# Where a decoder kernel's row scales are computed on VectorE: twelve single operations dealt out over two lead-in stretches

### What is the reference?

```python
def _layernorm(x, axis=-1, eps=1e-05):
    m = jnp.mean(x, axis=axis, keepdims=True)
    v = jnp.var(x, axis=axis, keepdims=True)
    return (x - m) / jnp.sqrt(v + eps)
...
x = x + _L0_attn_ref(_layernorm(x, axis=-1), ...)     # causal self attention, 16 heads of 8, with rotary embedding
x = x + _L0_xattn_ref(_layernorm(x, axis=-1), ctx_1024, ...)  # "wide" cross attention, 16 heads of 64, 77 keys
x = x + _L0_ffn_ref(_layernorm(x, axis=-1), ...)
x = x + _L1_attn_ref(_layernorm(x, axis=-1), ...)
x = x + _L1_xattn_ref(_layernorm(x, axis=-1), ctx_1024, ...)
x = x + _L1_ffn_ref(_layernorm(x, axis=-1), ...)
```

### What was edited?

Self attention takes the statistics of batches 4 to 15 in iteration 1, right behind `normalise`, together with operations 0 to 2 of their chain; operations 3 to 6 go into iteration 1 and 7 to 11 into iteration 2, each behind one `top` or `rest`. The chain of the wide stage's batches 0 to 7 is dealt out three operations an iteration over iterations 13 to 16, behind the three `top`s. The chain of its batches 8 to 15 goes one operation behind each of the eight key copies of the lead, and one in each of iterations 0 to 3. Waits for the last operation (`scale_made`) stand ahead of the first use.

```diff
--- before.py
+++ after.py
@@ -790,15 +790,35 @@
                     dve.scalar_tensor_tensor(out=p2[:, g, :, :], in0=pT[v % 2][:, :, :], scalar=PSCALE, in1=p1[:, g, :, :],
                                              op0=ALU.mult, op1=ALU.subtract).then_inc(s.ptc, 1)
 
+            def scale(t, i):
+
+                if t == 1 and i in (1, 3, 4, 5):
+                    scale_op(dve, m, "first", 4, B, (1, 3, 4, 5).index(i) + 3)
+                if t == 2 and i < 5:
+                    scale_op(dve, m, "first", 4, B, i + 7)
+                if B // 2 + 5 <= t < B // 2 + 9 and i % 2 == 1:
+                    scale_op(dve, m, "wide", 0, B // 2, 3 * (t - B // 2 - 5) + i // 2)
+
             for t in range(N):
+                if t == 4:
+                    scale_made(dve, m, "first", 4)
+                if t == B // 2 + 5:
+                    stats_done(dve, m, "self", B // 2)
                 if valid(t):
                     wait(dve, s.xt, t - 1)
                     normalise(dve, m, xn[:, t % 2, :], t).then_inc(s.xn, 1)
+                if t == 1:
+                    first_stats(dve, m, 4, B)
+                    scale_ops(dve, m, "first", 4, B, 0, 3)
                 top(t - 2, 3)
+                scale(t, 0)
                 rest(t - 2, 0)
                 top(t - 1, 0)
+                scale(t, 1)
                 rest(t - 2, 1)
+                scale(t, 2)
                 top(t - 1, 1)
+                scale(t, 3)
                 if valid(t - 3):
                     wait(dve, s.pv, 4 * (t - 2))
                     wait(dve, s.nrm, t - 3)
@@ -820,20 +840,13 @@
                         dve.tensor_copy(m.wT[:, n // 2, 4 * (n % 2):4 * (n % 2) + 4, :], turn_bank(n)).then_inc(s.turn_kept, 1)
                     clip_step(dve, m, 2)
                 rest(t - 2, 2)
+                scale(t, 4)
                 top(t - 1, 2)
+                scale(t, 5)
                 rest(t - 2, 3)
-                if t == 1:
-                    first_stats(dve, m, 4, B)
-                if 2 <= t < 4:
-                    for step in range(2):
-                        scale_step(dve, m, 4, B, 2 * (t - 2) + step)
                 if valid(t - 5):
                     wait(dve, s.res, t - 4)
                     row_stats(dve, m, "self", t - 5)
-                if B // 2 + 5 <= t < B // 2 + 5 + SCALE_STEPS:
-                    if t == B // 2 + 5:
-                        stats_done(dve, m, "self", B // 2)
-                    scale_step(dve, m, 0, B // 2, t - B // 2 - 5)
             dve.wait_ge(s.turn_kept, 3)
             stats_done(dve, m, "self", B)
 
@@ -1413,6 +1426,7 @@
 
             for r in range(4):
                 if r == 2:
+                    scale_made(dve, m, "wide", 0)
                     normalise(dve, m, xn[:, 0, :], 0).then_inc(s.xn, 1)
                     normalise(dve, m, xn[:, 1, :], 1).then_inc(s.xn, 1)
                 to, come = folded(r, 1)
@@ -1428,22 +1442,21 @@
                 keep_keys(dve, n)
                 if n < 10:
                     slot_step(dve, m, n // 2 + 1)
-                else:
-                    scale_step(dve, m, B // 2, B, n // 2 - 5)
+                scale_op(dve, m, "wide", B // 2, B, n // 2)
             for t in range(TAIL):
                 nk = H + 4 * t
                 more_k = nk < H * B // GB
                 if t >= 2:
                     add(t - 2)
                     stats(t - 2)
-                if t == 1:
-                    scale_step(dve, m, B // 2, B, 3)
                 top(t, 0)
                 if t == 9:
                     stats_done(dve, m, "wide", 8)
                 if t >= 9:
                     scale_ops(dve, m, "lin", 0, 8, 4 * (t - 9), 4 * (t - 8))
                 top(t, 1)
+                if t < 4:
+                    scale_op(dve, m, "wide", B // 2, B, 8 + t)
                 total(t, 0)
                 if more_k:
                     keep_keys(dve, nk)
@@ -1454,6 +1467,8 @@
                 total(t, 2)
                 if more_k:
                     keep_keys(dve, nk + 2)
+                if t == 6:
+                    scale_made(dve, m, "wide", B // 2)
                 rows(t + 2)
                 if more_k:
                     keep_keys(dve, nk + 3)
```

### What did one profiled run look like?

How to read it: one execution, slowest core, us unless ns; L and a number is a source line. 1 busy time by engine, 2 the same in 40 slices (tenths; PEclk the granted TensorE clock), 3 DMA queues, 4 the chain that set the end, 5 groups by cost and what they waited for, 6 DMA issues and landing times. The chain is left out here.

```text
span 684.8 us, 14254 instructions
## 1 busy us (share of the span) xinstructions
PE 631.6 (92%) x4394; PEld 455.6 (67%) x4394; DVE 460.2 (67%) x1263; ACT 441.0 (64%) x1471; POOL 227.6 (33%) x394
## 2 busy tenths in 40 slices
PE   3889999979899999999967999998799989999998
PEld 1667677656466666767744788776466647776688
DVE  3788888978565665769988898898488811122133
ACT  1679999874566665669754999998277764333400
POOL 2325545420131322224655777773032200000000
PEclk9999999999999999999998999999599999999999
DMA  5500000001374755541200000000200001102002
GB/s 150 158 1 2 2 1 1 2 2 34 81 177 104 175 135 136 136 98 40 76 1 1 2 2 1 2 2 2 92 2 1 2 15 32 32 31 60 17 0 62
DMA packets 56240, 32.06 MB, mean 47 GB/s; under 512 B 2290, under 2 KB 54507, under 8 KB 56171
## 3 DMA queue, kind: packets, MB, share of 16 engines
q1 hardware_dynamic: 55451, 30.69, 17.5%
q10 hardware_dynamic: 720, 0.52, 0.3%
HBM read 20.07 MB, written 11.14 MB: 46 GB/s over the span
## 5 line engine op out<-in xcount | busy, mean ns | idle before, releaser
L1595 POOL TENSOR_TENSOR wide_prob<-wide_prob,wide_rec 128x385 f32<-128x385 f32 (+1 forms) x48 | 42.4, 884 | 127.3 <-DVE wide_rec L1392 127.3
L2204 DVE TENSOR_TENSOR eo<-ex_pE,b 64x512 f32 (+1 forms) x32 | 22.0, 689 | 90.3 <-PE ex_pE L2171 90.1
L877 ACT ACTIVATE self_prob<-self_pS,self_mx 128x128 f32<-128x128 f32 x256 | 73.6, 384 | 12.6 <-DVE self_mx L783 10.9
L2187 ACT ACTIVATE ex_hT<-ex_pH,ex_b 128x512 f32<-128x512 f32 x64 | 42.0, 687 | 57.9 <-DVE ex_b L2197 41.4
L1652 ACT ACTIVATE wide_prob<-bank,wide_mx 128x77 f32<-128x77 f32 x256 | 60.9, 354 | 15.3 <-DVE wide_mx L1385 15.3
L600 ACT ACTIVATE cross_prob<-bank,cross_mx 128x77 f32<-128x77 f32 x256 | 62.9, 349 | 4.4 <-DVE cross_mx L524 4.2
L2171 PEld LDWEIGHTS ex_pE<-w,ex_hT 128*128 128x128 f32 x512 | 58.3, 192 | 3.3 <-issue 3.3
L2171 PE MATMUL ex_pE<-w,ex_hT 128*128 128x128 f32 x512 | 58.3, 275 | 0.0
L2160 PE MATMUL ex_pH<-slotsT,w 128*128 (+1 forms) x128 | 56.2, 593 | 1.1 <-DVE slotsT L2060 1.1
L783 DVE TENSOR_REDUCE self_mx<-self_pS 128x4 f32<-128x512 f32 x64 | 43.8, 685 | 17.8 <-PE self_pS L686 17.7
L531 DVE SCALAR_TENSOR_TENSOR cross_p<-bank,cross_p 77x512 f16<-77x512 f32 x64 | 43.6, 682 | 9.5 <-ACT cross_p L607 9.3
(11 more groups left out here) (251 smaller groups left out, 1584.7 us busy)
## 6 DMA issues: line engine op xcount, KB each, us to landing
wide_mixed<-wide_mixed_hbm SPq DMA_DIRECT2D x16, 576.0 KB, 4.3
wide_mixed_hbm<-wide_made SPq DMA_DIRECT2D x10, 512.0 KB
w<-in_L_ffn_w_dram SPq DMA_DIRECT2D x16, 256.0 KB, 2.9
wide_mixed_hbm<-wide_made SPq DMA_DIRECT2D x6, 384.0 KB
x<-in_x_dram SPq DMA_DIRECT2D x4, 256.0 KB, 3.4
out_dram<-cb_res SPq DMA_DIRECT2D x4, 256.0 KB, 2.3
wide_mixed_hbm<-wide_made SPq DMA_DIRECT2D x6, 128.0 KB
wide_mixed_hbm<-wide_made SPq DMA_DIRECT2D x7, 104.0 KB
```

The lines of the kernel that those rows point to most:

```text
L877: ins = act.activation(prob[:, g, i, :], SC(v)[:, i, :], ACT.Exp, bias=mx[:, g, i:i + 1])
```

### How fast was the old version?

| what | value |
|---|---|
| median of 3 runs | 685.4 us (684.16 to 686.34) |
| profiled execution, own time / span | 686.64 us / 684.8 us |
| busy in the span: PE, DVE, ACT, POOL | 631.6, 460.2, 441.0, 227.6 us |
| self attention, 25.0 to 35.5 us: PE busy, DVE busy, granted clock | 9.04 us, 7.79 us, 0.84 |
| 35.5 to 45.5 us | 9.32 us, 7.77 us, 0.83 |
| 45.5 to 53.0 us | 7.47 us, 6.90 us, 1.00 |
| 53.0 to 60.5 us | 7.50 us, 6.44 us, 1.00 |
| 113.0 to 121.0 us | 7.84 us, 7.06 us, 1.00 |
| 121.0 to 129.8 us | 7.67 us, 8.06 us, 1.00 |

### Did it help?

Faster: a run takes 0.66% less time than it did.

With the change the kernel takes 681.76 us (median of 20 runs, 677.47 to 685.47) against 685.86 us before (20 runs, 683.53 to 690.14): a ratio of 0.9934 with a 95% interval of 0.9909 to 0.9958, 0.7% faster. The wide spread follows TensorE's mean granted clock: the nine executions of the change between 677.5 and 679.7 us have 0.980 to 0.985, the eleven between 681.4 and 685.5 us 0.970 to 0.977.

The account below looks back on a forecast made before the run. TensorE was taken to set self attention's pace, except where it waits for VectorE's normalised rows. Gains of 5.5 us early, about 1 in iterations 13 to 16 and perhaps 0.5 in the lead, together 7, turn 685.4 into 678.5 us (675.0 to 682.8).

Parts of the forecast that it names:

- The statistics fit the gap: Self attention: 2.41 us of statistics, plus about 1.4 us of operations, fit VectorE's 4.50 us wait for first scores.
- The rival way to end slower: Last rows land late, statistics hold first maxima some 2 us, dealt-out operations delay maxima: about 687 us; chance of slower 0.04.
- The intervals lose more than their waits, by the clock: Self attention, iterations 2 to 4: first two intervals lose 3.01 and 2.42 us, beyond their waits, through slower matmuls after pauses.
- Dealing out the wide stage's chain returns 1 us in iterations 13 to 16: Self attention: aggregate and chain stretch two intervals by about 2 us; with VectorE nearly full, dealing out returns about 1 us.
- The wide lead gives 0.5 us: Lead of the wide stage: its last key copy comes earlier, giving perhaps 0.5 us.
- The gain reaches the end: Later stages are chained to self attention, so the 7 us gain should reach the kernel's end, at about 678.5 us.

### Why was the prediction right, and where it was not?

**The main cause.** The kernel is faster because TensorE no longer waits for VectorE's normalised rows at the starts of iterations 2, 3 and 4 of self attention (an iteration takes in one batch). Before, it waited 2.40, 1.32 and 0.64 us there, and its clock was granted 0.84 and 0.83 in the two iterations in between; with the change the waits are 0.42 us and nothing, the clock stays at 1.00, and from the start of iteration 2 to that of iteration 5 it is 22.76 us in place of 28.05. With this early part alone the kernel took 679.21 us on one chip and 677.22 us on another (685.63 and 686.38 before); with the late part alone it took 686.02 us against 685.63. So the early part is the whole gain.

**The statistics fit the gap: right.** The forecast put the statistics, the aggregate and two small operations into the 4.50 us ahead of the first maxima. They ended 0.65 us before the scores came, no transfer was waited for, and the first maxima began at 17.50 us (17.77 before). The rival way to end slower, rows landing late, did not come about.

**The intervals lose more than their waits, by the clock: right.** With only the statistics moved, the 1.60 and 0.63 us waits of the chain's blocks were still there, so was a stretch of slow clock (0.83) behind the longer of them, and the halved clock was about 3.4 us in sum in place of 6.8; that kernel took 682.64 us, 3.0 us less than before, where the whole early part gave 6.4 us on that chip. A wait does not bring its own stretch each time: with the late part alone the stretch behind the 2.40 us wait ran at full clock and the one behind the next wait, of 1.43 us, at 0.70. The size was cut too far: of 7.8 us at most the forecast kept 5.5, for exponentials still to be waited for and operations between maxima. In the profile 7.69 us came back, 7.4 us without the earlier start: the scores of iteration 2 waited 0.21 us for an exponential, and a dealt-out operation costs little.

**Dealing out the wide stage's chain returns 1 us in iterations 13 to 16: wrong, and this step had the wrong mechanism.** From iteration 13's transpose to the first context transpose the kernel took 22.48 us, against 21.99 before: 0.5 us lost. The forecast took the old blocks to stretch two intervals by about 2 us (8.56 and 8.08 us, 1.6 us over the pace of 7.52), took VectorE's fullness for the limit, and did not look at what GpSimd does at the chosen places. The third operation of each of the first three of these iterations stood where GpSimd runs a masking operation of 1.04 us, and took 0.83 us in place of 0.16, ending with it; TensorE then waited 0.62 us for the split behind it. With the three operations moved to where GpSimd is idle, each but the aggregate (0.63 us) took 0.16 us, the stretch took 21.25 us, 0.7 us less than before, and the kernel 677.50 us over four runs. The Trainium skill, "SBUF — State Buffer", section "Who interferes with whom", says that VectorE and GpSimd share one pair of SBUF ports under an exclusive lock, taken by VectorE operations with two SBUF inputs or in a two-port mode, and that the later of the two waits for the whole instruction of the other. The trace agrees, with 0.84 us for a tensor-scalar operation (no row shows whether it ran in a two-port mode) and 0.83 us for one with two SBUF inputs; the maxima, which read PSUM, kept their 0.68 us beside GpSimd's operations.

**The wide lead gives 0.5 us: right.** It gave 0.4 us (18.32 us from the first fold to the first wide scores, 18.73 before).

**The gain reaches the end: right in the profile by terms that cancel, 3.3 us off in the median.** 678.5 us was forecast and 681.76 measured, inside the range of 675.0 to 682.8. In the profiled execution the gain is 7.4 us against 7.0 forecast, and that is partly luck: the early part gave about 2 us more than the forecast's 5.5, iterations 13 to 17 took 0.7 us where 1 us was to come back, and the clock took as much as it gave. TensorE leads by 7.0 us at the end of self attention. In the drain (the last iterations, while the wide stage's weights are turned) its clock then fell to half for 6.8 us, which it did not before, and took 2.0 us back; between 345 and 372 us the execution of before had more halved clock, which gave 1.9 us. The forecast took the later stages as fixed. In the median of the 20 executions the gain was 4.1 us: ten of them needed 682 to 685.5 us, at a mean clock of 0.970 to 0.977, and no trace of one was taken, so where they lost it stays open. In six further runs, beside before on one chip, the median gain was 6.8 us (679.58 us against 686.38). There the early part alone was a further 2.36 us faster; the two profiles put 0.5 us of that on iterations 13 to 16 and 2.1 us on the drain's clock, less 0.4 us won in the lead. The intervals overlap, and whether the dealt-out chains have a part in the drain's clock is not shown: with the late part alone, which deals them out too, the drain ran at full clock in 8.72 us.

### What carries over to other kernels?

Waits on TensorE at the heads of iterations can cost more than their length: here waits of 4.36 us in sum went down to 0.42 us, and the stretch from the first transpose to iteration 5 became 7.4 us shorter, because matmuls no longer ran at half clock for 6.8 us behind them. Single small operations, put between large ones of the same engine, are nearly free, but the place must be chosen by the other engines' timelines as well: the small scale operations on SBUF operands, put beside a GpSimd operation of 1.04 us, ended when that one ended. A lead won early is worth checking mark by mark to the end, since later stages can take some of it back.

### What did the runs show of the hardware that was not expected?

- A dealt-out operation of 0.16 us between two large VectorE operations put the next one back by 0.07 us (117.40 to 117.47 us), where the same operation in a chain with its own waits took 0.20 us.
- TensorE's matmuls first took their full-clock times at 19 to 21 us in six profiles and at about 25 to 26 us in two; one kernel, the early part alone, is among both. Before, the statistics hid this (the transpose of iteration 2 started at 25.02 us after a rise near 20 us), and now it moves the transpose between 22.6 and 24.7 us.
- The halved stretches ahead of iteration 5 are 6.8 us in sum in both kernels that keep all three waits, but in one as two pieces, behind the first and the second wait, and in the other as one, behind the second. What decides where they lie is not shown.
